# Normalisations off VectorE, queries' maxima from the stacked copy, and a reordered prologue

### Which function is being tuned?

```python
x = x + attention(layernorm(x), Wq, bq, Wk, bk, Wv, bv, Wo, bo)   # mask: i-128 <= j <= i
x = x + einsum('bsi,oi->bso', layernorm(x), sign(weight))
# attention: softmax(q k^T / 4, masked to -1e4) + 1e-9, times v, then Wo and bo
# layernorm(x) = (x - mean) / sqrt(var + 1e-5)
```

### Which lines change?

The first normalisation moves from VectorE to ScalarE, as x times rs plus (-mean times rs), with the bias computed on GpSimd. The second one is no longer computed as a tensor: x2 itself is transposed, the sign matrix has the mean of each of its columns over the inputs subtracted once, which takes the row's mean out of the product, and the row's rs is multiplied in when the product is added to x2. The bf16 queries for the maxima are the upper halves of the first 16 stacked rows of q_stack, and q_16, q_max and their DMAs go. In the prologue the clearing of q_stack moves from VectorE to GpSimd, in two parts, k_stack's is split in two as well, and the order on every engine puts the first pair's queries, keys and maxima first. VectorE's statistics for the first normalisation are taken earlier in the slot.

```diff
             def rsqrt1(b, p):
...
                 g.tensor_tensor(rs1[:, :], ve1[:, :], half[:, :], ALU.pow).then_inc(rs1_done, 1)
+                g.tensor_scalar(nm1[:, :], mv1[:, :, 0], -1.0, None, ALU.mult).then_inc(nm1_done, 1)
+                pool.wait_ge(rs1_done, n + 1)
+                pool.wait_ge(nm1_done, n + 1)
+                g.tensor_tensor(nmr1[:, :], nm1[:, :], rs1[:, :], ALU.mult).then_inc(nmr1_done, 1)
...
             rsqrt1(0, 0)
+            make_windows(0)
             rsqrt1(0, 1)
-            make_windows()
+            make_windows(1)
+            g.memset(q_stack[:, :, 2 * P:].bitcast(F32), 0.0).then_inc(q_zeroed, 1)
+            g.memset(k_stack[:, :, 0:2 * P].bitcast(F32), 0.0).then_inc(k_zeroed, 1)
             rsqrt1(0, 2)
             sum_v(0, 0)
+            g.memset(k_stack[:, :, 2 * P:].bitcast(F32), 0.0).then_inc(k_zeroed, 1)
             sum_v(0, 1)
...
+            def norm1(b, p):
+
+                i, _ = halves(p)
+                n = PAIRS * b + p
+                act.wait_ge(nmr1_done, n + 1)
+
+                wait(act, t1_filled, n)
+                for j in range(2):
+                    last = a.activation(xn[:, j], xs[:, i, j], ACT.Identity, bias=nmr1[:, j:j + 1], scale=rs1[:, j:j + 1])
+                last.then_inc(xn_done, 1)
...
-            def q_16_part(b, p):
-                g = PAIRS * b + p
-                act.wait_ge(q_hi_done, g + 1)
-                a.activation(q_16[:, :, :], q_hi[:, :, :].bitcast(F32), ACT.Copy).then_inc(q_16_done, 1)
...
-                if part["tqv"]:
-                    q_16_part(*part["tqv"])
+                if part["ln"]:
+                    norm1(*part["ln"])
...
             v.memset(ones[:, :], 1.0).then_inc(ones_done, 1)
-            v.memset(q_stack[:, :, :].bitcast(F32), 0.0).then_inc(q_zeroed, 1)
-            v.memset(v_ones[:, :, :, DK:], 1.0).then_inc(memset_done, 1)
...
-            def norm1(b, p):
...
-            def norm2(b, t):
...
             def slot(b, t):
                 now, part = parts(b, t)
-                if part["ff"]:
-                    norm2(*part["ff"])
                 if part["mx"]:
                     row_max(*part["mx"], 0)
                 if part["op"]:
                     normalise(*part["op"])
+                if part["ln"]:
+                    stats1(*part["ln"])
...
-                if part["ln"]:
-                    stats1(*part["ln"])
...
-                    v.tensor_tensor(x2[:, i], ga[:, 0:D], x2[:, i], ALU.add).then_inc(y_done, 1)
+                    dve.wait_ge(rs2_done, TILES * bb + tt + 1)
+                    v.scalar_tensor_tensor(x2[:, i], ga[:, 0:D], rs2[:, i:i + 1], x2[:, i], ALU.mult, ALU.add).then_inc(y_done, 1)
...
-                if part["ln"]:
-                    norm1(*part["ln"])
...
+            def centre_signs():
+
+                dve.wait_ge(sign_filled, 1)
+                for c in range(C):
+                    last = v.scalar_tensor_tensor(w_sign[:, c, :], ga[:, 0:D], -1.0 / D, w_sign[:, c, :].bitcast(F32),
+                                                  ALU.mult, ALU.add)
+                last.then_inc(w_sign_done, 1)
...
+            q_16 = q_stack[:, :, :].bitcast(BF16).rearrange("p h (q w) -> p h q w", w=2)[:, :, :, 1]
+
             def max_scores(b, t, i, turns=(mx_banks,)):
...
-                    pe.wait_ge(q_max_set[g % 2], 32 * (g // 2 + 1))
+                    pe.wait_ge(q_stacked[t // 2 % 2], 96 * (PAIRS // 2 * b + t // 4 + 1))
...
-                                      q_max[64 * rg:64 * rg + DK, h, aq:aq + QB],
+                                      q_16[64 * rg:64 * rg + DK, h, at:at + QB],
...
             def turn_x2(b, t, later):
                 n = TILES * b + t
-                pe.wait_ge(xn2_done, n + 1)
+                pe.wait_ge(x2_done, n + 1)
...
-                    last = nc.tensor.transpose(gb[:, P * c:P * (c + 1)], xn2[:, P * c:P * (c + 1)], ident[:, :])
+                    last = nc.tensor.transpose(gb[:, P * c:P * (c + 1)], x2[:, t % 2, P * c:P * (c + 1)], ident[:, :])
...
+            def sum_signs():
+
+                pe.wait_ge(v_done, 3)
+                for c in range(C):
+                    last = mm(ga[:, 0:D], ones[:, 0:P], w_sign[:, c, :].bitcast(F32), start=c == 0, stop=c == C - 1)
+                last.then_inc(sign_filled, 1)
...
-            for p in range(2):
-                t1(0, p, sc_bank[p])
-            for p in range(2):
-                if p == 0:
-                    pe.wait_ge(w_lo_done, 1)
-                both(q_proj, 0, p)
...
+            t1(0, 0, sc_bank[0])
+            pe.wait_ge(w_lo_done, 1)
+            both(q_proj, 0, 0)
+            pe.wait_ge(w_lo_done, 2)
+            both(k_proj, 0, 0, gb)
+            t1(0, 1, sc_bank[1])
+            pe.wait_ge(w_lo_done, 3)
+            both(v_proj, 0, 0, ga)
+            both(q_proj, 0, 1)
+            both(k_proj, 0, 1, gb)
             pe.wait_ge(memset_done, 2)
             pe.wait_ge(windows_done, 6)
             for t in range(3):
```

More of the change, by code:

```diff
@@ L76, in build @@
         ident16 = sb("ident16", [P, P], BF16)
-        ones = sb("ones", [P, P])
+        ones = sb("ones", [P, 2 * P])
         edges = sb("edges", [P, 2, QB], BF16)
@@ L86, in build @@
         rs1 = sb("rs1", [P, 2])
+        nm1 = sb("nm1", [P, 2])
+        nmr1 = sb("nmr1", [P, 2])
         xn = sb("xn", [P, 2, D])
@@ L91, in build @@
         q_lo = sb("q_lo", [P, C, 2 * P], F32R)
-        q_16 = sb("q_16", [P, C, 2 * P], BF16)
         k_hi = sb("k_hi", [P, 2, C, 2 * P], F32R)
@@ L98, in build @@
         k_stack = sb("k_stack", [P, H, 4 * P], F32R)
-        q_max = sb("q_max", [P, HB, 4 * P], BF16)
         k_max = sb("k_max", [P, HB, P + ROWS], BF16)
@@ L125, in build @@
         ve2 = sb("ve2", [P, 1])
-        rs2 = sb("rs2", [P, 1])
-        xn2 = sb("xn2", [P, D])
+        rs2 = sb("rs2", [P, 2])
         t2_hi = sb("t2_hi", [P, C, P], F32R)
@@ L157, in build @@
         ones_done = sem("ones_done")
-        ones_stacked = sem("ones_stacked")
+        ones_stacked = [sem("ones_stacked0"), sem("ones_stacked1")]
         windows_done = sem("windows_done")
@@ L166, in build @@
         bn1_done, mv1_done, ve1_done, rs1_done, xn_done = map(sem, ("bn1_done", "mv1_done", "ve1_done", "rs1_done", "xn_done"))
+        nm1_done, nmr1_done = sem("nm1_done"), sem("nmr1_done")
         t1_filled, xt_hi_done, xt_lo_done = map(sem, ("t1_filled", "xt_hi_done", "xt_lo_done"))
-        q_filled, q_hi_done, q_16_done, q_lo_done = map(sem, ("q_filled", "q_hi_done", "q_16_done", "q_lo_done"))
+        q_filled, q_hi_done, q_lo_done = map(sem, ("q_filled", "q_hi_done", "q_lo_done"))
         k_filled, k_hi_done, k_16_done, k_lo_done = map(sem, ("k_filled", "k_hi_done", "k_16_done", "k_lo_done"))
@@ L183, in build @@
         op_filled, xb_done, x2_done, bn2_done, mv2_done = map(sem, ("op_filled", "xb_done", "x2_done", "bn2_done", "mv2_done"))
-        ve2_done, rs2_done, xn2_done = map(sem, ("ve2_done", "rs2_done", "xn2_done"))
+        ve2_done, rs2_done, sign_filled = map(sem, ("ve2_done", "rs2_done", "sign_filled"))
         t2_filled, t2_hi_done, t2_lo_done = map(sem, ("t2_filled", "t2_hi_done", "t2_lo_done"))
@@ L242, in load_x @@
                 sp.dma_start(xs[:, i], x_pair[b, p]).then_inc(x_loaded[i], 16)
-            def set_q_max(b, p):
-                i, _ = halves(p)
-                g = PAIRS * b + p
[L248 to L252, removed]
             def stack_q(b, p, c):
@@ L259, in stack_q @@
                 wait(sp, sc_filled, SC_FILLS * (TILES * (b - 1) + 2 * p + 2))
-                if g == 0:
-                    sp.wait_ge(q_zeroed, 1)
+                if g < PAIRS:
+                    sp.wait_ge(q_zeroed, 1 if g == 0 else 2)
                 sp.wait_ge(q_hi_done, g + 1)
@@ L284, in stack_k @@
                 wait(sp, sc_filled, SC_FILLS * (2 * g - 2))
-                if g == 0:
-                    sp.wait_ge(k_zeroed, 1)
+                if g < 2:
+                    sp.wait_ge(k_zeroed, g + 1)
                 sp.wait_ge(k_hi_done, g + 1)
@@ L311, in slot @@
                     load_xr(*part["xr"])
+                if part["k"]:
+                    for c in range(C):
+                        stack_q(*part["k"], c)
                 if part["ks"]:
@@ L327, in slot, with stack_ones @@
                     sp.dma_start(y_tile[bb, tt], x2[:, i]).then_inc(y_stored[i], 16)
+            def stack_ones(i):
+                sp.wait_ge(k_zeroed, i + 1)
+                for c in range(C):
+                    at = 64 * c + 3 * DK
+                    sp.dma_start(k_stack[at:at + 1, HB * c:HB * (c + 1), 2 * P * i:2 * P * (i + 1)].bitcast(F32),
+                                 ones[0:HB, :]).then_inc(ones_stacked[i], 16)
             load_x(0, 0)
             load_x(0, 1)
-            load_x(0, 2)
-            set_q_max(0, 0)
+            for dst, src in ((bq, bq_c), (bk, bk_c), (bv, bv_c), (bo, bo_r)):
+                sp.dma_start(dst[:, :], src).then_inc(b_loaded, 16)
```

(130 more changed lines are left out.)

6 lines of the change are left out of this document (removed).

### What did one profiled run look like?

The page is one execution under the profiler, slowest core; times in us unless marked ns, Lnnn a source line. Parts: engine busy times, 40 slices in busy tenths (PEclk is TensorE's granted clock), DMA queues, the critical chain, the costliest instruction groups (busy, mean ns, idle before and its releaser), DMA issues.

```text
span 895.2 us, 31506 instructions
## 1 busy us (share of the span) xinstructions
PE 744.8 (83%) x13072; PEld 617.3 (69%) x13072; DVE 638.8 (71%) x1171; ACT 484.2 (54%) x1029; POOL 453.1 (51%) x582
## 2 busy tenths in 40 slices
PE   2668888888898888889888888988888898888874
PEld 1657777767777777667776677777776687776663
DVE  7565767778777677877778687776877866776643
ACT  1346655546656455665556466565656555455630
POOL 7235455556536445554546465465545544545641
PEclk9788999889999899999999899999999988899995
DMA  3787656566567476664557754665667734677310
GB/s 100 104 100 106 100 95 116 98 114 99 105 100 109 82 117 115 102 111 85 102 108 107 110 104 99 94 112 89 112 114 120 108 74 93 95 105 106 67 37 18
DMA packets 104190, 87.94 MB, mean 98 GB/s; under 512 B 11441, under 2 KB 104049, under 8 KB 104049
## 3 DMA queue, kind: packets, MB, share of 16 engines
q1 hardware_dynamic: 102112, 84.49, 57.6%
q10 hardware_dynamic: 1936, 1.45, 0.5%
HBM read 18.22 MB, written 8.39 MB: 30 GB/s over the span
## 4 chain that ended last, share of the span: by engine, by line
PE 48%; DVE 32%; issue 11%; POOL 3%; ACT 2%; SPq 2%; DMA 1%; DVEq 0%; POOLq 0%; ACTq 0%
PE gc L837 16%; DVE nmax L694 9%; PE sc L965 9%; PE pv L983 8%; PE ga L837 7%; DVE xn L651 6%; PE mx L924 2%; POOL rs L434 2%; DVE st L635 2%; PE mx L931 2%; PE ga L994 2%; PE gb L1006 2%; DVE st L785 2%; DVE k_lo L682 2%; ACT k_hi L498 2%
## 5 line engine op out<-in xcount | busy, mean ns | idle before, releaser
L536 ACT ACTIVATE prob<-sc 128x512 f32<-128x512 f32 x448 | 263.5, 595 | 223.8 <-PE sc L965 220.1
L965 PE MATMUL sc<-q_stack,k_stack 128*128 128x256 f32 (+1 forms) x1024 | 229.4, 316 | 14.0 <-ACT prob L536 11.0
L694 DVE TENSOR_REDUCE nmax<-mx 128x6 f32<-128x960 f32 x188 | 194.7, 1036 | 5.4 <-PE mx L931 4.2
L965 PEld LDWEIGHTS sc<-q_stack,k_stack 128*128 128x128 f32 x1024 | 159.0, 197 | 52.4 <-issue 30.3
L419 POOL TENSOR_SCALAR_AFFINE_SELECT prob<-prob 128x1024 f32<-128x1024 f32 x128 | 154.9, 1210 | 0.0
L983 PE MATMUL pv<-prob,v_ones 128*32 128x128 f32 x3840 | 150.6, 285 | 0.1
L432 POOL TENSOR_SCALAR ve<-mv 128x1 f32<-128x1 f32 x64 | 14.0, 219 | 261.7 <-DVE mv L789 261.7
L661 DVE SCALAR_TENSOR_TENSOR xn<-x,mv,rs 128x256 f32<-128x256 f32 x64 | 81.4, 1272 | 63.4 <-POOL rs L434 63.4
L416 POOL TENSOR_SCALAR_AFFINE_SELECT prob<-prob 128x1024 f32<-128x1024 f32 x112 | 122.8, 1096 | 7.5 <-ACT prob L536 7.5
L983 PEld LDWEIGHTS pv<-prob,v_ones 128*32 128x32 f32 x3840 | 95.9, 112 | 27.7 <-issue 4.2
L674 DVE SCALAR_TENSOR_TENSOR q_lo<-gc,bq,q_hi 128x256 fp32r<-128x256 f32 x64 | 28.0, 480 | 83.1 <-ACT q_hi L487 83.1
(11 more groups left out here) (136 smaller groups left out, 1572.1 us busy)
## 6 DMA issues: line engine op xcount, KB each, us to landing
q_stack<-q_hi SPq DMA_DIRECT2D x128, 128.0 KB, 3.8
k_stack<-k_hi SPq DMA_DIRECT2D x128, 128.0 KB, 4.6
xs<-x SPq DMA_DIRECT2D x32, 256.0 KB, 4.4
q_stack<-q_lo SPq DMA_DIRECT2D x64, 128.0 KB, 4.6
k_stack<-k_lo SPq DMA_DIRECT2D x64, 128.0 KB, 4.8
xr<-x SPq DMA_DIRECT2D x64, 128.0 KB, 2.1
out<-x SPq DMA_DIRECT2D x64, 128.0 KB, 3.4
q_max<-q SPq DMA_DIRECT2D x64, 64.0 KB
```

The lines of the kernel that those rows point to most:

```text
L536: a.activation(prob[:, own:nxt + 1:nxt - own, 2 * f:2 * f + 2, :], sc, ACT.Exp, scale=SCALE).then_inc(exp_done, 1)
L694: v.tensor_reduce(nmax[:, n % 2, :].rearrange("p (r h) -> p r h", r=C)[:, :, h0:h0 + m], banks[:, :, 0:WIN * m].rearrange("p r (h k) -> p ...
L965: last = mm(sc_bank[f % 2][:, 2 * P * j:2 * P * j + q], k_stack[:, h, ak:ak + P], q_stack[:, h % HB, P * t:P * t + q], start=True, stop=True)
```

### How fast was the old version?

| quantity | before |
|---|---|
| median time of 3 runs | 903.35 us |
| the profiled execution's own time | 896.96 us |
| its span | 895.2 us |
| TensorE matmuls busy | 744.8 us (83%) |
| VectorE busy | 638.8 us (71%) |
| ScalarE busy | 484.2 us (54%) |
| GpSimd busy | 453.1 us (51%) |
| TensorE busy in 220 to 420 us | 174.30 us of 200, granted clock 0.95 |
| mean granted clock of TensorE | 0.926 of full speed |

### What was predicted before the run?

The prediction took TensorE to set the pace in the long middle, its standstills mostly waits for VectorE. From 903 us it took 45 for the middle and 8 for the prologue, giving 850 us, range 822 to 876 us.

### What happened to the run time?

The kernel now needs 10.3% less time.

The changed kernel takes 811.11 us (median of 4 runs, 802.16 to 813.86), against 903.88 us for the kernel before in the same comparison. The ratio is 0.897, with a 95% interval of 0.889 to 0.905.

What follows compares the result with a forecast made beforehand.

Steps and rivals of the forecast that it cites:

- 45 us for the middle: Middle of the kernel: a good half of the 82 us of TensorE's two waits for VectorE would be gained, 45 us.
- its other waits would grow as it ran ahead: Middle: TensorE's waits for ScalarE's exponentials and the remaining chains would grow, so only 45 of 82 us were counted.
- the two waits on VectorE: Middle: TensorE waiting for the second normalisation's output, 14.1 us, and row maxima, 6.3 us, per 200 us; 82 us over 800.
- both passes as relief: Whole kernel: the change takes both normalising passes, of 1.27 and 1.17 us per tile, from VectorE, 154 us of work.
- nearly whole: Middle: TensorE's wait for the second normalisation's output, 14.1 us in 200 us, should close almost entirely.
- The counter-case: Strongest way to no gain, in small matmuls and scores: some 895 us; chance of a time within 2%, 0.08.
- slower weight loads: Small matmuls: bf16 queries read at every second element slow the weight loads of 4008 of them; no separate size.
- a delayed exponential: ScalarE: its normalisation ahead of the exponentials delays the scores; no separate size.
- 8 us forecast: Prologue: some 6 us from memsets leaving VectorE's start, perhaps 2 us from the new order of maxima and projections.

### Why was the prediction wrong in size and right in direction?

**The cause of the outcome.** The gain comes from TensorE's no longer waiting for the second normalisation's output. With that part of the change alone the kernel took 794.6 us, 111 us below the kernel before and below the 811.1 us of the whole. The wait was 58.3 us over the span. With that part alone the middle (from the first score to the last exponential) lost 56.2 us of TensorE's idle time and 33.0 us of its busy time, and the drain behind it 11.9 us. The wait paid more than its length because the granted clock fell behind it. After one such wait of 2.41 us, in the kernel before, the clock was 0.50 over 6 us of matmuls. With the gap filled by useless transposes, and no engine's work taken away, the kernel before took 871.1 us instead of 905.6, at a clock of 0.99 instead of 0.94 in the middle. The Trainium skill, TensorE: Matmul & The Clock Gate, "What's actually happening", says that the throttled state is the default and activity releases it; by that rule the kernel with the gap filled would show the higher clock, and the trace agrees, with 0.99 against 0.94.

**The step that failed: 45 us for the middle, on the ground that TensorE was already busy for 174 of 200 us and that its other waits would grow as it ran ahead.** The forecast read busy time as work that stays. The middle gave 77.7 us: 46.9 us of idle time, about the size forecast, and 30.8 us of busy time, from the same matmuls at a clock of 0.97 instead of 0.94. With 30.8 us more in the sum it would have said 819 us, and with the drain below as well 807 us, near the 811.1 measured. The profile of the kernel before had the evidence: stretches such as 190 to 200 us, with TensorE busy for 6.79 us at a mean clock of 0.66.

That the idle time came out near 45 us is partly luck. The forecast had put the two waits on VectorE at 82 us and taken a good half. Of the 88.3 us that they were over the span (58.3 for the second normalisation, 30.0 for the row maxima) 68.5 us closed, and 27.4 us of waiting for exponentials opened. But that wait did not grow because TensorE ran ahead. It was 11.0 us before, 10.1 us with the second normalisation's change alone, and 11.8 us in the fastest kernel of all, the changed one with the first pass back on VectorE. It grew to 38.4 us only with the first pass on ScalarE. With that pass back on VectorE, the idle time in the middle fell by 73.6 us (106.4 to 32.8), nearer to the 82 us than to their half.

**A term left out: the drain.** The forecast counted only the middle and the prologue. Behind the last exponential the statistics, the square root and the normalising pass of each of the last tiles stood in the chain that ended last. The drain went from 32.9 to 20.8 us, 12.1 us of the gain. With the second pass computed again by VectorE, for no reader, it took 29.5 us.

**Which part of the change brings it.** The forecast counted both passes as relief. That the second one's wait would close "nearly whole" held. VectorE's load in itself was the lesser matter in the changed kernel: there the second pass put back with nobody reading it costs 15.7 us, against 111 us for taking it off VectorE and out of TensorE's path in the kernel before. In the kernel before VectorE's load did count, through the same wait: with the first pass alone moved, and its statistics earlier, the wait for the second one's output fell from 58.3 to 13.6 us, and the kernel took 841.1 us.

**The counter-case: slower weight loads and a delayed exponential.** The forecast's way to no gain had two halves. The first did not come: the weight loads of queries read at every second element take 92 ns in the mean and their matmuls 231 ns (94 and 237 ns before; all over the whole span, at a mean granted clock of 0.965 now and 0.926 before). The second half did, though it was not large enough to eat the gain. The first normalisation on ScalarE holds up the last exponential of a slot, TensorE's wait for exponentials is 38.4 us instead of 11.0, and the changed kernel with that one move undone takes 762.9 us. It costs 48 us of the 141 us that the rest of the change brings. The forecast entered it only as a road to no gain, not as a term of the sum.

**The prologue: 8 us forecast, 5.0 measured.** The memsets left VectorE's start, and the first statistics did start 7.2 us earlier, at 4.43 us, and 2.2 us of that were given back. On the way to the first score lie a square root of 3.09 us and a wait of 4.71 us for the first row maximum; how much each gave back was not isolated.

### What carries over to other kernels?

Price a gap of TensorE as its length plus the time that the matmuls behind it lose at the lower clock. The granted clock by 10 us slices shows where that is, and a few useless matmuls in the gap measure it. When work is moved to another engine, look at which exponential, copy or bank release stands right behind it in the new engine's list. A free 46% of ScalarE was no help here, since the two passes stood ahead of what TensorE waits for. Try the parts of a combined change one by one, and count the drain as its own stage.

### What did the runs show of the hardware?

**One VectorE instruction at three prices.** The normalising pass over 128x256 elements, with its inputs in SBUF, takes 475 ns, 0.93 us or up to 1.31 us. With the second normalisation's change alone the first normalisation met GpSimd's masking:

```profile
225.34 1.09 POOL L415 TENSOR_SCALAR_AFFINE_SELECT prob<-prob 128x1024 f32<-128x1024 f32 x1
226.39 1.27 POOL L418 TENSOR_SCALAR_AFFINE_SELECT prob<-prob 128x1024 f32<-128x1024 f32 x1
```

```profile
225.61 2.33 DVE L650 SCALAR_TENSOR_TENSOR xn<-xs,mv,rs 128x256 f32<-128x256 f32 x2
```

With the queries' copy and the prologue changed too, and the statistics earlier in the slot, it fell after the masks, in a gap of GpSimd (at 211.44 us, where GpSimd had ended its masks at 210.77 and began nothing before 213.89). All 58 of these passes that were recorded took (min/median/max ns)

```profile
L660 DVE SCALAR_TENSOR_TENSOR xn<-xs,mv,rs x58: 471/476/480, 57.5 to 674.8; 128x256 f32<-128x256 f32 x58
```

Two passes take 0.86 us there, for 2.33. In the drain of the kernel before, the second pass took 0.93 us beside a GpSimd addition of 0.72 us, and 0.48 us with GpSimd idle. The shift out of the masks may be a part of the step from 794.6 to 762.9 us; it was not tried by itself. The Trainium skill, SBUF — State Buffer, "Who interferes with whom", says that a VectorE instruction with two SBUF inputs contends with a GpSimd instruction that reads SBUF, and one with at most one such input, outside its two-port modes, does not. The traces agree: the last addition of the changed kernel, the same kind of instruction with one large input in PSUM, took 473 to 484 ns in all 64 cases, in 47 of them with a mask or an addition of GpSimd running at the same time.

**Useless work that saves time.** 384 transposes, 48.4 us of TensorE work in all, put where TensorE waits for the second normalisation's output, made the kernel before 34 us faster (905.6 to 871.1 us).
